# Projection in tiles of 128, 128 and 32 rows with values by tokens, in a three-layer unfold-attention kernel

**Profiler page.** How to read it: one execution, slowest core, us unless ns; L and a number is a source line. 1 busy time by engine, 2 the same in 40 slices (tenths; PEclk the granted TensorE clock), 3 DMA queues, 4 the chain that set the end, 5 groups by cost and what they waited for, 6 DMA issues and landing times.

```text
span 7728.3 us, 186127 instructions
## 1 busy us (share of the span) xinstructions
PE 7431.8 (96%) x52148; PEld 3114.7 (40%) x52148; DVE 4991.8 (65%) x9805; ACT 3979.4 (51%) x7375; POOL 1528.7 (20%) x1510
## 2 busy tenths in 40 slices
PE   3899989999999999999999999999999999899999
PEld 1434434444444444444444444444444433343333
DVE  3577757777777777777777777777777677322222
ACT  0256646666666666665666666666666566400000
POOL 0212112222222222222222222222222200110000
PEclk9889989999999999999999999999999999999999
DMA  3212222232222223222222222222322222321100
GB/s 71 61 56 63 61 54 80 71 81 68 80 70 75 76 64 79 70 80 69 80 70 80 70 77 72 71 78 65 80 69 80 68 67 64 67 46 18 32 18 4
DMA packets 494544, 503.17 MB, mean 65 GB/s; under 512 B 249504, under 2 KB 376080, under 8 KB 493412
## 3 DMA queue, kind: packets, MB, share of 16 engines
q1 hardware_dynamic: 493780, 492.97, 23.9%
HBM read 352.15 MB, written 138.27 MB: 63 GB/s over the span
## 4 chain that ended last, share of the span: by engine, by line
PE 93%; DVE 2%; ACT 1%; issue 1%; DMA 1%; SPq 1%; ACTq 0%; POOL 0%; DVEq 0%; POOLq 0%
PE wsum L826 20%; PE two L807 19%; PE score L815 19%; PE aux L749 13%; PE score L973 9%; PE aux L776 5%; PE aux L724 2%; PE two L959 1%; PE two L982 1%; PE aux L734 1%; PE aux L761 1%; PE aux L760 1%; ACT Pt L1051 1%; PE wsum L966 1%; DVE mxs L1265 1%
## 5 line engine op out<-in xcount | busy, mean ns | idle before, releaser
L1265 DVE TENSOR_REDUCE mxs<-two 128x1 f32<-128x512 f32 x6144 | 4051.8, 685 | 1694.4 <-PE two L807 1676.5
L1051 ACT ACTIVATE Pt<-score 128x512 f32<-128x512 f32 x6144 | 3483.5, 598 | 2359.9 <-PE score L815 2331.0
L815 PE MATMUL score<-Q,K 111*128 111x512 bf16 x6144 | 2352.4, 383 | 54.0 <-ACT Pt L1051 29.5
L807 PE MATMUL two<-K,Q 108*128 108x512 bf16 x6144 | 2360.1, 385 | 32.4 <-DVE mxs L1265 16.8
L826 PE MATMUL wsum<-Pt,Vh 128*32 128x256 f32 x24576 | 1650.5, 386 | 1.9 <-ACT Pt L1051 1.8
L749 PE MATMUL aux<-T3c,wc 96*108 96x512 f32 x2304 | 1199.1, 608 | 20.4 <-DVE qn L1253 14.8
L807 PEld LDWEIGHTS two<-K,Q 108*128 108x128 bf16 x6144 | 618.5, 101 | 1279.3 <-DVE mxs L1265 597.0
L815 PEld LDWEIGHTS score<-Q,K 111*128 111x128 bf16 x6144 | 598.4, 98 | 1173.7 <-ACT Pt L1051 960.7
L826 PEld LDWEIGHTS wsum<-Pt,Vh 128*32 128x32 f32 x24576 | 642.7, 109 | 805.8 <-issue 434.5
L1448 POOL COPY Vh<-Vall 128x144 f32 (+1 forms) x384 | 117.9, 307 | 3220.9 <-PE wsum L826 3219.4
L973 PE MATMUL score<-Vall,w2s 96*128 (+1 forms) x1536 | 676.8, 597 | 0.0
(11 more groups left out here) (133 smaller groups left out, 3565.6 us busy)
## 6 DMA issues: line engine op xcount, KB each, us to landing
qkp<-parts SPq DMA_DIRECT2D x192, 324.0 KB
wc<-wc_all SPq DMA_DIRECT2D x87, 486.0 KB
Q<-qkp SPq DMA_DIRECT2D x384, 108.0 KB
K<-qkp SPq DMA_DIRECT2D x384, 108.0 KB
OPc<-o_pad SPq DMA_DIRECT2D x48, 742.5 KB
Rb<-rden_pad SPq DMA_DIRECT2D x192, 185.6 KB
o_pad<-On SPq DMA_DIRECT2D x1536, 20.6 KB
Q<-qkp SPq DMA_DIRECT2D x384, 72.0 KB
```

The lines of the kernel that those rows point to most:

```text
L807: mm(p1_bank(k, par, alone), Q6[0:PROD, par, tile], K6[0:PROD, par, s * SPAN + i * BANK:s * SPAN + (i + 1) * BANK], start=True, stop=True) ...
L815: mm(score[i][:, :], K6[:, par, tile], Q6[:, par, s * SPAN + i * BANK:s * SPAN + (i + 1) * BANK], start=True, stop=True).then_inc(p2_ready, 1)
L1051: act.activation(Pt[:, kt % 4, i * BANK:(i + 1) * BANK], score[i][:, :], ACT.Exp, scale=SCALE).then_inc(exp_done, 1)
L1265: dve.tensor_reduce(mxs[:, s // 2, i, (s % 2) * 8 + q:(s % 2) * 8 + q + 1], p1_bank(2 * (8 * s + q) + i, par, alone), AX_X, ALU.max).then_ ...
```

**Timings so far.**

| what | value |
|---|---|
| time, median of 3 runs | 7722.94 us (7715.83 to 7727.11) |
| the profiled execution's own time | 7730.2 us |
| its span | 7728.3 us |
| TensorE matmul busy | 7431.8 us, 96% |
| VectorE, ScalarE, GpSimd busy | 65%, 51%, 20% |
| chain that ended last, TensorE's share | 93% |
| granted TensorE clock, mean | 0.986 |

**Reference program.**

```python
for wr, br, wqkv, we, be in (layer 1, layer 2, layer 3):
    cols = unfold(t)                                  # (4, 288, 4096)
    cols_n = layernorm_cols(cols, ln_g, ln_b)
    cols = emha(cols_n, wr, br, wqkv, we, be) + cols
    t = fold(cols)
...
# emha
xr = einsum('bdn,ed->ben', x, wr) + br
q, k, v = split(xr.T @ wqkv.T, 3)                     # each (tokens, 144)
attn = softmax(einsum('bhsnd,bhsmd->bhsnm', q, k) * SCALE)   # 8 heads, 4 quarters of 1024
o = einsum('bhsnm,bhsmd->bhsnd', attn, v)
return einsum('ben,fe->bfn', o, we) + be
```

**Patch.** Queries and keys are projected in two tiles of 128 rows and one of 32 rows; the third is laid as four groups of 32 partitions, each with 128 tokens. Values are projected with the tokens' pixels as weights and the projection matrix as the moving operand, so that they come out by tokens; they are scaled on their way out of PSUM. The value bias no longer passes through the values: it is multiplied with the output matrix once per layer, and the result is loaded as a row of the output weights. GpSimd's product runs in six instructions, and TensorE's main loop begins at instruction slot 186. The stores of tiles 1 and 2 are issued ahead of the last load of queries and keys in a step.

```diff
+WIDE = (BANK, BANK, P)
-MT = 3 * E // 4
-VA = 2 * DH
+QK = 2 * E
...
+        return nc.Fori(lo, hi, 1, engines=bass.OrderedEngineSet([eng.engine]), hint_back_edge=True,
+                       head_slot={} if slot is None else {eng.engine: slot})
...
 # per layer, TensorE
+                pe.wait_ge(wprep_out, 6 * L + 5)
+                for a in range(2):
+                    last = mm(misc[0:32, P:P + 9 * C], bv[:, a:a + 1].to_broadcast([FR, 32]),
+                              wes[:, a * 9 * C:(a + 1) * 9 * C], start=(a == 0), stop=(a == 1))
...
 # TensorE
+            def spread_rstd4(g):
+                pe.wait_ge(rstd4_done, START + g)
+                for j in range(4):
+                    last = mm(aux[0][32 * j:32 * j + 32, P:2 * P], guess[:, 1, j:j + 1].to_broadcast([P, 32]),
+                              ident[:, :], start=True, stop=True)
+                last.then_inc(rb4_ready, 1)
...
-                last = mm(aux[t % 2][0:MT, :], wc[:, i * 3 * E + t * MT:i * 3 * E + (t + 1) * MT],
+                last = mm(aux[t][:, :], wc[:, i * 3 * E + t * P:i * 3 * E + (t + 1) * P],
                           T3c[:, par, i:i + ROWS, :].rearrange("p y x -> p (y x)"), start=(i == 0), stop=(i == 2))
...
-            def turn_v(g, a2):
-                pe.wait_ge(act_split, START + 5 * g + 5)
-                pe.wait_ge(qn_ready, START + 4 * g + 3 + a2)
-                for a in range(2 * a2, 2 * a2 + 2):
-                    o = (a % 2) * E
-                    pe.transpose(aux[a2][:, o + VA:o + E], vrow[:, 1, a * P:(a + 1) * P], ident[0:MT, 0:MT])
-                    last = pe.transpose(aux[a2][:, o:o + VA], vrow[0:VA, 0, a * P:(a + 1) * P],
-                                        ident[0:VA, 0:VA])
-                last.then_inc(vt_ready, 1)
+            def qkv_rest(g, par):
+                pe.wait_ge(qn_ready, START + 3 * g + 1)
+                for i in range(3):
+                    for j in range(4):
+                        last = mm(aux[0][32 * j:32 * j + 32, 0:P], wc[:, i * 3 * E + 2 * P:i * 3 * E + QK],
+                                  T3c[:, par, i + 2 * j:i + 2 * j + 2, :].rearrange("p y x -> p (y x)"),
+                                  start=(i == 0), stop=(i == 2))
+                last.then_inc(qkv_ready, 1)
+            def v_tokens(g, par, j):
+                if j % 2 == 0:
+                    pe.wait_ge(qn_ready, START + 3 * g + (3 if j == 0 else 2))
+                o = (j % 2) * E
+                for i in range(3):
+                    last = mm(aux[j // 2][:, o:o + E],
+                              T3c[:, par, i + 2 * j:i + 2 * j + 2, :].rearrange("p y x -> p (y x)"),
+                              wc[:, i * 3 * E + QK:(i + 1) * 3 * E], start=(i == 0), stop=(i == 2))
+                if j % 2:
+                    last.then_inc(vt_ready, 1)
...
-                qkv_slots = (9, 10, 11, 14, 15, 16, 17, 18, 20, 21, 22, 24)
+                qkv_slots = (9, 10, 11, 14, 15, 16)
+                v_slots = (21, 22, 24, 25)
...
-                            if q in (27, 28):
-                                turn_v(g, q - 27)
-            steps(pe, step)
+                            if q == 18:
+                                qkv_rest(g, par)
+                                spread_rstd4(g)
+                            if q in v_slots:
+                                j = v_slots.index(q)
+                                if j == 2:
+                                    pe.wait_ge(ct_ready, START + 2 * n + 3)
+                                v_tokens(g, par, j)
+            steps(pe, step, slot=186)
...
 # ScalarE: value_rows is gone; take_rstd4 at slot 19
+            def take_rstd4(g):
+                act.wait_ge(rb4_ready, START + g + 1)
+                act.activation(rstd4[:, :], aux[0][:, P:2 * P], ACT.Copy).then_inc(rstd4_done, 1)
...
-                act.activation(Vall[:, bass.ds((g % VRING) * 4 + 2 * a2, 2), :].rearrange("p k e -> p (k e)"),
-                               aux[a2][:, 0:2 * E], ACT.Copy).then_inc(vt_used, 1)
+                for j in range(2 * a2, 2 * a2 + 2):
+                    last = act.activation(Vall[:, bass.ds((g % VRING) * 4 + j, 1), :].rearrange("p k e -> p (k e)"),
+                                          aux[a2][:, (j % 2) * E:(j % 2 + 1) * E], ACT.Copy, scale=guess[:, 1, j:j + 1])
+                last.then_inc(vt_used, 1)
...
 # VectorE: three scalings, at slots 13, 17, 20, and three residues, at 15, 19, 22
+                dve.wait_ge(rstd4_done if t == 2 else rstd_done, START + g + 1)
+                dve.tensor_tensor(qn[:, t, 0:n], aux[t % 2][:, 0:n], (rstd4 if t == 2 else rstd)[:, :],
+                                  ALU.mult).then_inc(qn_ready, 1)
...
 # GpSimd
-                pool.tensor_tensor(OPc[0:NR, :, :, :].rearrange("c a y x -> c (a y x)"),
-                                   OPc[0:NR, :, :, :].rearrange("c a y x -> c (a y x)"),
-                                   Rb[:, :, :, :].rearrange("c a y x -> c (a y x)"), ALU.mult).then_inc(norm_done, 1)
+                for a in range(2):
+                    for y in range(0, 2 * ROWS + 2, 6):
+                        last = pool.tensor_tensor(OPc[0:NR, a, y:y + 6, :], OPc[0:NR, a, y:y + 6, :],
+                                                  Rb[:, a, y:y + 6, :], ALU.mult)
+                last.then_inc(norm_done, 1)
```

More of the change, by code:

```diff
@@ L51 @@
 FR = NR + 1
+WQ = 3 * E + 2 * FR
 FOLDS = (0, 5, 10, 14, 18)
@@ L77, in constants @@
     cover = np.broadcast_to(cover, (PAIRS, 4, 32, 4 * IMG)).transpose(1, 2, 0, 3).reshape(P, PAIRS * 4 * IMG)
+    one_row = np.zeros((FR, 2), np.float32)
+    one_row[NR, 0] = 1.0
     inside = np.zeros((1, 2, PAD, PAD), np.float32)
@@ L103, in preact_block, with loop @@
     UN = UNITS * HEADS
-    def loop(eng, lo, hi):
-        return nc.Fori(lo, hi, 1, engines=bass.OrderedEngineSet([eng.engine]), hint_back_edge=True)
+    def loop(eng, lo, hi, slot=None):
+        return nc.Fori(lo, hi, 1, engines=bass.OrderedEngineSet([eng.engine]), hint_back_edge=True,
+                       head_slot={} if slot is None else {eng.engine: slot})
     with ExitStack() as ctx:
@@ L148, in preact_block @@
         wc = sb("wc", [TQ, 9 * E])
-        cq = sb("cq", [MT, 4])
+        cq = sb("cq", [P, 3])
+        one_row = sb("one_row_s", [FR, 2])
+        bv = sb("bv", [FR, 2])
+        bes = sb("bes", [32, 9 * C])
         wes = sb("wes", [FR, 2 * 9 * 32])
@@ L168, in preact_block @@
         rstd = sb("rstd", [P, BANK])
[L169 to L172, removed]
+        rstd4 = sb("rstd4", [P, P])
+        qn = sb("qn", [P, 3, BANK])
+        resid = sb("resid", [P, 3, BANK])
+        parts = sb("parts", [P, 3, 3, BANK], BF16)
         Vall = sb("Vall", [P, VRING * 4, E])
@@ L282, in preact_block @@
         LATE = (UN - LEAD) // 2
+        part_incs = (16, 16, 64)
         def qy(m):
@@ L309, in low_parts, with steps @@
             eng.nop(nofuse=True)
-            eng.tensor_copy(parts[:, t, 1, :], resid[:, t, :]).then_inc(m_done, 1)
+            n = WIDE[t]
+            eng.tensor_copy(parts[:, t, 1, 0:n], resid[:, t, 0:n]).then_inc(m_done, 1)
             eng.wait_ge(m_done, START + 3 * g + t + 1)
-            eng.tensor_tensor(parts[:, t, 2, :], resid[:, t, :], parts[:, t, 1, :], ALU.subtract).then_inc(l_done, 1)
-        def steps(eng, step, between=lambda: None):
+            eng.tensor_tensor(parts[:, t, 2, 0:n], resid[:, t, 0:n], parts[:, t, 1, 0:n],
+                              ALU.subtract).then_inc(l_done, 1)
+        def steps(eng, step, between=lambda: None, slot=None):
             step(0, 0, 0, True, False, first=True)
@@ L322, in steps @@
             between()
-            with loop(eng, LEAD // 2, (UN - LEAD) // 2) as r:
+            with loop(eng, LEAD // 2, (UN - LEAD) // 2, slot) as r:
                 step(2 * r, r, 0, True, True)
@@ L405, in load_image @@
             def load_image(g, par):
-                sp.wait_ge(qkv_ready, START + 4 * (g - 1))
+                sp.wait_ge(qkv_ready, START + 3 * (g - 1))
+                sp.nop(nofuse=True)
+                sp.wait_ge(vt_ready, START + 2 * (g - 1))
+                sp.nop(nofuse=True)
                 sp.wait_ge(sum_step, START + 5 * (g - 1))
@@ L426, in load_weights @@
             def load_weights(g):
-                sp.wait_ge(qkv_ready, START + 4 * g)
-                sp.wait_ge(act_split, START + 5 * g)
+                sp.wait_ge(qkv_ready, START + 3 * g)
+                sp.wait_ge(act_split, START + 3 * g)
                 sp.wait_ge(r_ready, START + 3 * g)
+                sp.nop(nofuse=True)
+                sp.wait_ge(vt_ready, START + 2 * g)
                 sp.nop(nofuse=True)
@@ L436, in store_part @@
             def store_part(g, t):
-                lo = VA if t == 2 else 0
-                row = MT * t
                 sp.wait_ge(l_done, START + 3 * g + t + 1)
                 sp.nop(nofuse=True)
[L441 to L444, removed]
```

(130 more changed lines are left out.)

89 lines of the change are left out of this document (44 added, 45 removed).

**Outcome.** Run time went down by 2.3%.

| | before | changed |
|---|---|---|
| median | 7719.49 us (7715.83 to 7727.11, 4 runs) | 7536.63 us (7528.85 to 7547.04, 4 runs) |
| ratio to before, 95% interval | 1 | 0.9766 [0.9754, 0.9778] |
| span of the profiled execution | 7728.3 us | 7535.9 us |

The account below looks back on a forecast made before the run. TensorE was taken as the bound, busy 128.88 of 131 us in two steps. Gains of 235 us (86 steps), perhaps 20 (ten chunks) and 10 (slot), less 5 to 10 for weight preparation, gave 7465 us, range 7390 to 7560.

Parts of the forecast that it names:

- Prices of the new work: In each main-loop step: values by tokens 3.0 us, 32-row tile and its spread 1.0 us; 11.9 us becomes 9.2 us.
- What leaves TensorE's stream there should leave the time almost whole: In the main loop, TensorE's removed work shortens the time almost fully: 2.7 us in each of 86 steps, 235 us.
- That VectorE and ScalarE lose work, and so set no limit: In the main loop, both lose a scaling and two row copies, so neither becomes the limit; no size given.
- The loop's slot, 10 us of gain: TensorE's main loop at a fixed instruction slot: 10 us allowed, as only 2.1 us of two steps are not busy.
- Ahead of the first step: Before the main loop: ten chunks give perhaps 20 us more gain; longer weight preparation takes 5 to 10 us back.
- The pieces, off the path: GpSimd's product in six instructions stays off the path that sets the time; no size given.
- The rival way, 3 us or more of holding in each step for the third tile's passage: Passage TensorE-ScalarE-VectorE-TensorE before first values eats the gain, near 7750 us; chance of slower by over 0.2%: 0.05.

**Why the prediction was right in direction and price, and too large by 75 us.**

The main cause of the measured 183 us is TensorE's shorter projection. In each of the 86 attention steps that carry one, its work fell from 11.9 us (twelve matmuls of 512 tokens for four 108-row tiles, 10.3 us, and transposes of the values, 1.6 us) to 9.2 us, or 9.3 us in the steps that also fold (every second one from the eleventh on). That the stream sets the time is shown from the other side: with every value matmul issued twice, each step grew by 2.98 us (2.94 us with folding) and the kernel by 281 us.

The prediction added up a gain of 258 us: 235 from the steps, 20 from the ten chunks ahead of them, 10 from the loop's slot, less 5 to 10 for the weight preparation. From trace to trace 192.4 us came. Of the 65 us between, some 42 are missing in the steps, 16 ahead of them and 10 at the slot; 3 us came after the steps.

**Prices of the new work: right.** Forecast were 3.0 us for the values by tokens, 1.0 us for the 32-row tile and its spread, and 2.7 us less a step; the trace has 2.98 to 3.09, 1.02, and 2.65 to 2.75. Four 32-row matmuls on separate groups of 32 partitions run side by side: a round of four costs 0.68 / 3 = 0.23 us, as much as one 128-row matmul of 128 columns (0.89 / 4 = 0.22). The Trainium skill says this of such outputs on page "TensorE: Matmul & The Clock Gate", section "Why this matters for your kernels"; the trace agrees with those numbers.

**"What leaves TensorE's stream there should leave the time almost whole": the step that failed.** The steps shortened by 192.6 us over 86, not 235. Per step 2.65 to 2.75 us left, and 0.25 us (without folding) or 0.70 us (with it) came back in attention matmuls and folds that the change never touched. The prediction read TensorE as busy for 128.88 of 131 us and took that for a full stream. But a matmul's record covers part of its waits. A step has 32 slots, and an even slot with nothing but its two matmuls for row maxima and two for scores takes 1.08 us where it has to wait for ScalarE's exponentials of the slot before, and 0.88 us where another matmul stood just ahead. Slot 28 in the kernel before, with transposes ahead of it (0.89 us from 3016.24 to 3017.13):

```profile
3016.24 0.39 PE L807 MATMUL two<-K,Q 108*128 108x512 bf16 x1
3016.47 0.38 PE L815 MATMUL score<-Q,K 111*128 111x512 bf16 x1
3016.69 0.38 PE L807 MATMUL two<-K,Q 108*128 108x512 bf16 x1
3016.91 0.38 PE L815 MATMUL score<-Q,K 111*128 111x512 bf16 x1
3017.13 0.26 PE L760 MATMUL aux<-ident_s,vrow 108*128 108x108 f32 x1
```

The same slot in the changed kernel, with nothing ahead (1.07 us from 3061.11 to 3062.18); the wait shows on the weight load (PEld) of the second score matmul:

```profile
3061.11 0.38 PE L869 MATMUL two<-K,Q 108*128 108x512 bf16 x1
3061.33 0.38 PE L877 MATMUL score<-Q,K 111*128 111x512 bf16 x1
3061.55 0.38 PE L869 MATMUL two<-K,Q 108*128 108x512 bf16 x1
3061.95 0.10 PEld L877 LDWEIGHTS score<-Q,K 111*128 111x128 bf16 x1 [0.53 <-ACT Pt L1123]
3061.96 0.39 PE L877 MATMUL score<-Q,K 111*128 111x512 bf16 x1
3062.18 0.38 PE L869 MATMUL two<-K,Q 108*128 108x512 bf16 x1
```

Projection matmuls were filling such waits. The attention matmuls of slots 18, 21 and 28 lost the filling that stood ahead of them, and grew by 0.2 to 0.3 us each; slot 27 grew by 0.15, while slots 26 and 31 shrank by 0.2 and 0.3, and the 0.25 us of a step is the net of such shifts. Some 0.1 us in slot 21 goes with a new copy on ScalarE: it takes the spread of the inverse deviation (3362.18, 0.27 us) between two exponentials, and slots 20 and 21 together take 3.22 us where an unfilled pair takes 3.11; that is read from the order in the trace and was not tried. In folding steps slot 21 with its value group takes another 0.28 us. There the value matmuls wait for VectorE's scaling of the third tile, which stands behind the reciprocal of the denominators:

```profile
3304.07 0.53 DVE L1374 RECIPROCAL rden_t<-den_t 128x64 f32<-128x64 f32 x1
3304.53 0.22 DVE L1329 TENSOR_TENSOR qn<-aux,rstd 128x128 f32<-128x128 f32 x1
3304.80 0.79 PEld L821 LDWEIGHTS aux<-wc,T3c 96*128 96x128 f32 x6 [0.53 <-DVE qn L1329]
```

Of the 86 steps, those with the reciprocal have this wait and no others do, also four early ones that do not fold; slot 21 is 0.13 us longer there. Moving the reciprocal was not tried.

That VectorE and ScalarE lose work, and so set no limit, held for their totals and not for the order of their items. That such waits hang on ScalarE's order is shown by three runs. Two of the four value groups stood one slot later, with ScalarE's copies of the values after odd slots: 70 us were lost. The same matmuls with the copies one slot later, after even slots, took 7516.4 us: 90 us less, and 20 us less than the changed kernel, where the prices of filled and unfilled slots gave 14. With all four groups in one lump the kernel took 7606.5 us; there the copies after an odd slot cost 0.54 us a step, and slots that had been filled wait again.

**The loop's slot, 10 us of gain: not borne out.** Without the fixed slot the changed kernel took 7632.1 us, because TensorE then stood for about 2 us at each branch back, 65.0 us in 34 waits between 1500 and 6000 us. The kernel before had no such gap for a slot to close. So the slot should bring nothing over the kernel before, but without it the new loop body would have kept 88 us of the 183. The prediction looked for a gain in the old loop's gaps; the new loop's place was the question.

**Ahead of the first step: wrong by some 16 us.** Forecast were 20 us less for ten chunks and 5 to 10 us more for weight preparation. The first chunk's statistics begin at 190.4 us against 172.0, 18.4 us later, and from there to the first step the time is 14.8 us shorter (245.1 against 259.9), at a mean granted clock of 0.77 against 0.81. The larger miss was the preparation, which now also multiplies the value bias by the output weights: its passes, one a layer, follow each other every 31 us in place of 25.

**The pieces, off the path: not contradicted.** With GpSimd's product in one piece and no fixed slot the kernel took 7641.5 us, against 7632.1 with the six pieces and no fixed slot, with intervals that overlap.

**The rival way, 3 us or more of holding in each step for the third tile's passage: not of that size.** The changed steps are 2.0 to 2.5 us shorter. Where the passage holds the stream, behind the reciprocal, it does so by 0.28 us or less.

**What to carry to other kernels.**

Price matmuls from the start of one to the start of the next, and read how long the same group takes with and without other work ahead of it: if the two differ, the other work fills a wait, and removing it gives back less than it costs. Where an engine copies results out between items that a full stream needs, place the copy where the stream has a long matmul that does not need that engine. When the length of a loop body changes, look for a gap at its branch back before judging the change; here it was worth more than half of the gain.

**What was not expected of the hardware.**

TensorE stops for about 2 us at the branch back of the same loop body in one place of the instruction stream and not in another (32 gaps over 1.5 us in 64 steps against none), although the branch, the body and its semaphores are the same. Which places are good was not tried: the loop was run at one fixed slot and without one. In the changed kernel VectorE stops in the same way where a round begins, between 1500 and 6000 us (total, times, longest):

```profile
DVE mxs L1343 <- issue: 86.7, 34, 2.7
```

Its list has no such wait in the kernel before. This one costs TensorE little: it falls into the start of a folding step, and slots 0 to 7 of those steps take 21.4 us against 21.3 in the kernel before.
